# Final sums of a mixture-of-experts block: four neighbouring tokens to a partition

## The diff under test

In a group of n tiles (n is 4, or 3 in the last group) partition p now holds the n neighbouring tokens n p to n p + n - 1 of the group. The load has one piece of 8 KB for each partition, the store one of 2 KB (6 KB and 1.5 KB in the last group). So that the products give the same tokens, both take as weights every n-th column of the group's columns, from column k on. The moving operands, the number and size of the products, the buffers and the waits are as they were; the turning of `combine` into `combT` and its copy too.

```diff
-                for t in group(j):
-                    at_t = slice((t - j * CT) * 128, (t - j * CT + 1) * 128)
-                    nc.tensor.matmul(bank[j % 2][:, at_t], hT[:, t * 128:(t + 1) * 128], ident[:, :], start=True, stop=False)
-
-                    last = nc.tensor.matmul(bank[j % 2][:, at_t], combT[j % 2][:, at_t], b2_rows[:, :], start=False, stop=True)
+                n = len(group(j))
+                for k in range(n):
+                    at_k = slice(k * 128, (k + 1) * 128)
+                    every = slice(k, n * 128, n)
+                    nc.tensor.matmul(bank[j % 2][:, at_k], hT[:, j * CT * 128:(j * CT + n) * 128][:, every], ident[:, :],
+                                     start=True, stop=False)
+                    last = nc.tensor.matmul(bank[j % 2][:, at_k], combT[j % 2][:, every], b2_rows[:, :], start=False, stop=True)
                 last.then_inc(y_mm, 1)
...
                 sp.dma_start(z_in[j % ZR][:, 0:n, :, :].rearrange("p t k d -> p t (k d)"),
-                             choices[j * CT * 128:(j * CT + n) * 128, :].rearrange("(t p) c -> p t c", p=128)).then_inc(z_got[j % ZR], 16)
+                             choices[j * CT * 128:(j * CT + n) * 128, :].rearrange("(p t) c -> p t c", p=128)).then_inc(z_got[j % ZR], 16)
...
-                sp.dma_start(out_rows[j * CT * 128:(j * CT + n) * 128, :].rearrange("(t p) d -> p t d", p=128),
+                sp.dma_start(out_rows[j * CT * 128:(j * CT + n) * 128, :].rearrange("(p t) d -> p t d", p=128),
                              obuf[j % OR][:, 0:n, :]).then_inc(y_out[j % OR], 16)
```

## What the kernel has to compute

```python
x = hidden_states.reshape(-1, h)                   # 9088 x 128, after the layer norm
top_v, top_i = top_k(softmax(x @ gate_w.T), 4)
top_v = softmax(top_v)
combine = einsum('tk,tke->te', top_v, one_hot(top_i, 16))
routed = 0
for e in range(16):
    routed = routed + combine[:, e:e + 1] * mlp(x, re_w1[e], re_b1[e], re_w2[e], re_b2[e])
shared = (mlp(x, shared 0) + mlp(x, shared 1)) / 2
h = h + routed + shared
```

## Where the time went without the edit

| what | value |
|---|---|
| median of 3 runs | 2216.81 us (2206.25 to 2229.76) |
| the profiled execution | 2212.43 us, span 2210.6 us |
| PE busy | 1958.9 us (89%) |
| VectorE (DVE) / ScalarE (ACT) / GpSimd (POOL) busy | 63% / 61% / 65% |
| mean granted TensorE clock | 0.959 of full |
| loads `xT<-routed_rows`, 17 whole ones | 1024 KB each, median 7.4 us from issue to landing |
| stores `out_dram<-xT`, 17 whole ones | 256 KB each, median 4.9 us |
| the last stage, from its first load | 2139.1 us to the end of the span |

### Its profile

One profiled execution on the slowest core, in us unless ns is written; L12 is line 12 of the kernel. 1 busy time (PEld: TensorE's weight loads), 2 busy tenths in 40 slices (PEclk: granted clock), 3 DMA queues, 4 the chain that ended last, 5 costly groups with the idle time before them and its releaser, 6 DMA issues.

```text
span 2210.6 us, 68183 instructions
## 1 busy us (share of the span) xinstructions
PE 1958.9 (89%) x19314; PEld 1689.2 (76%) x19314; DVE 1392.0 (63%) x6228; ACT 1353.4 (61%) x4719; POOL 1443.6 (65%) x2220
## 2 busy tenths in 40 slices
PE   4988998999999999999968787876999999999985
PEld 4777776777777777777757666665999999999984
DVE  5777426777777777777754545453666666666655
ACT  3545326888888787888855555553555555555541
POOL 6777436777777777777746677776565656656554
PEclk7999879999999999999988999998999999999999
DMA  8899699960000000000011111111222222222249
GB/s 182 171 178 175 148 422 419 421 207 0 0 0 0 0 0 0 0 0 0 0 56 43 46 53 51 49 50 50 64 67 69 67 67 69 67 67 69 68 140 325
DMA packets 159489, 213.40 MB, mean 97 GB/s; under 512 B 28400, under 2 KB 128556, under 8 KB 149804
## 3 DMA queue, kind: packets, MB, share of 16 engines
q1 hardware_dynamic: 140166, 172.54, 26.5%
q0 software_dynamic: 18944, 38.60, 5.4%
q10 hardware_dynamic: 320, 1.54, 0.3%
HBM read 91.62 MB, written 120.98 MB: 96 GB/s over the span
## 4 chain that ended last, share of the span: by engine, by line
PE 58%; DVE 25%; issue 7%; DMA 3%; POOL 2%; ACT 2%; DVEq 1%; SPq 0%; POOLq 0%; ACTq 0%
PE bank L1593 12%; PE bank L1612 12%; PE bank L581 6%; DVE work L1077 5%; DVE region L1077 4%; PE bank L877 4%; PE bank L866 4%; PE bank L1307 3%; DVE region L1091 3%; PE bank L813 3%; PE bank L1317 3%; PE bank L803 2%; PE bank L859 2%; ACT xT L1358 2%; DMA xT<-routed_rows 2%
## 5 line engine op out<-in xcount | busy, mean ns | idle before, releaser
L1672 POOL DMA_INDIRECT routed_rows<-xT x300 | 350.8, 1169 | 245.2 <-DVE xT L1659 156.6
L1622 ACT ACTIVATE xT<-bank,xT 128x128 f32<-128x128 f32 x1200 | 343.2, 369 | 256.5 <-PE bank L1593 256.5
L1539 POOL DMA_INDIRECT slot_rows<-xT,work x284 | 275.8, 971 | 133.9 <-issue 81.3
L1635 DVE COPY xT<-region 128x1028 f32 x302 | 213.7, 708 | 222.1 <-issue 202.9
L1593 PE MATMUL bank<-xT 128*128 128x128 f32 x2408 | 333.3, 282 | 0.0
L1612 PE MATMUL bank<-xT 128*128 128x128 f32 x2400 | 317.8, 275 | 0.0
L1593 PEld LDWEIGHTS bank<-xT 128*128 128x128 f32 x2408 | 293.4, 192 | 9.5
L1612 PEld LDWEIGHTS bank<-xT 128*128 128x128 f32 x2400 | 292.9, 192 | 0.0
L954 POOL TENSOR_SCALAR work<-work 128x128 f32<-128x128 f32 x528 | 186.5, 382 | 85.5 <-DVE work L1083 85.5
L954 POOL TENSOR_SCALAR region<-region,work 128x128 f32<-128x128 f32 x512 | 180.9, 382 | 78.2 <-DVE work L1083 78.2
L1016 ACT ACTIVATE work<-work 128x128 f32<-128x128 f32 x528 | 204.4, 393 | 16.1 <-DVE work L1077 16.1
(11 more groups left out here) (261 smaller groups left out, 4306.3 us busy)
## 6 DMA issues: line engine op xcount, KB each, us to landing
slot_rows<-region SPq DMA_DIRECT2D x73, 1040.0 KB, 23.4
region<-in_x_dram SPq DMA_DIRECT2D x192, 196.0 KB
xT<-slot_rows SPq DMA_DIRECT2D x302, 65.0 KB
xT<-routed_rows SPq DMA_DIRECT2D x17, 1024.0 KB, 7.4
region<-in_L_ffn_re_w_dram SPq DMA_DIRECT2D x32, 256.0 KB, 5.8
routed_rows<-xT POOLq DMA_INDIRECT x300
slot_rows<-xT,work POOLq DMA_INDIRECT x284, 2.3
out_dram<-xT SPq DMA_DIRECT2D x17, 256.0 KB, 4.9
```

The source lines that it names most:

```text
L1539: nc.gpsimd.indirect_dma_start(slot_rows, bass.IndirectOffsetOnAxis(ap=send_to[q][:, j, k:k + 1], axis=0), send[q][:, j, k, :], None).then ...
L1622: nc.scalar.activation(act_r[u % 2][:, k, :], bank[2 + u % 2][:, k * 128:(k + 1) * 128], ACT.Gelu, bias=tile_w[u % 3][:, 2 * HIDDEN + k:2 ...
L1635: nc.vector.tensor_copy(tile_w[c % 3].unsqueeze(1), expert_w[:, bass.ds(e, 1), :]).then_inc(w_ready, 1)
L1672: nc.gpsimd.indirect_dma_start(routed_rows, bass.IndirectOffsetOnAxis(ap=y_to[u], axis=0), y_row[u], None).then_inc(y_sent[u], 16)
```

## A guess before measuring

The DMA engines were taken as the last stage's limit, with the compute engines keeping up. Larger pieces would save 0.27 us in each of about 17 groups: 2216.8 minus 4.6, or 2212 us, range 2202 to 2222 us.

## Measured

Run time stayed within half a per cent, up by 0.46%.

| | before | after |
|---|---|---|
| median of 20 runs each | 2213.28 us (2206.25 to 2229.76) | 2225.99 us (2212.65 to 2236.51) |
| ratio after / before | | 1.0046, 95% interval 1.0027 to 1.0065 |
| last stage in the profile, first load's issue to the end | 71.5 us (from 2139.1) | 81.6 us (from 2149.6) |
| first store's issue to the last one's, 17 steps | 56.6 us, 3.33 each | 67.6 us, 3.98 each |
| PE busy in 40 us of it (2160 to 2200) | 27.8 us | 40.0 us |

The ratio is worth 10 us (the two medians lie 12.7 us apart), and the stage is 10.1 us longer. The two profiled spans differ by 20.6 us, but the other 10.5 us had been lost before the stage began, in code that the change leaves as it was. Single executions of one kernel spread over more than 20 us, so only the stage's own length is read from a profile here.

The account below looks back on a forecast made before the run.

Parts of the forecast that it names:

- a DMA period of 3.4 us: Last stage: DMA engines set the pace, one group's store 3.38 us after the other, while PE needs 2.6 us.
- the strongest rival: PE's weight loads in the last stage: at 628 ns per strided load, 5.6 us a group, end 38 us later; chance 0.04.
- the large fill: Fill of slot_rows, nearest rows for large pieces: 7,953 packets carry 58.90 MB, 7.4 KB each, at 421 GB/s.
- the 4.6 us forecast: Last stage: large pieces remove 0.27 us from each of about 17 groups, 4.6 us in all.
- a DMA queue at 106.8%: Last stage, 2155 to 2200 us: the hardware queue's packets fill 106.8% of sixteen engines at 383 GB/s, taken as the limit.

## Afterwards

### Why the prediction was wrong

**The main cause: loading the weights from every fourth column made TensorE the limit of the last stage.** The prediction had TensorE finish a group in 2.6 us, as before, under a DMA period of 3.4 us, and so out of the way. With the change a product of the final sums takes 0.467 us instead of 0.222. A group is then 8 x 0.467 + 0.44 us for turning the combine weights, 4.17 us, and the trace shows the stores 4.16 us apart. From 2160 to 2200 us the engine was busy for all of the 40 us, at the full granted clock (1.00), where it had been busy for 27.8 us before, and its three kinds of products are 89% of the chain that ended last in the stage. With the strided weights alone, and loads and stores as before, the kernel was slower by 0.34% (0.12 to 0.56) and the stage 82.1 us long; with the whole change it was 0.46% (0.27 to 0.65) and 81.6 us; before the stage took 71.5 us. With only half of the products strided (ScalarE writing the turned combine weights in the right order), the ratio was 0.9990 (0.9969 to 1.0011). The forecast was 0.2% faster, the outcome 0.46% slower.

**The step that failed** is the judgement on the strongest rival. The prediction did name strided weight loads as the way to a slower kernel, but gave slower by over 1% a chance of 4% and the effect nothing in the sum, because "the 157 ns look like a fixed cost": the set-up's loads of 32 columns, 112 bytes apart, took 157 ns each. That row could not carry it. A record's length is not the pitch at which records follow each other: the plain loads have 201 ns in a record and a pitch of 111, and of those set-up loads 147 come in 5.88 us, one every 40 ns, so about four of them run side by side. Nor does a load of 32 columns tell what one of 128 costs. The rival that the prediction worked out against this, 628 ns a load and 5.6 us a group, was wrong in two places: 628 ns stretches the record's length fourfold, where the pitch came out at 233 ns; and eight times a load counts one load for each product, though the rows before have 142 loads for 71 tiles, two for each. The two errors pull opposite ways, and so 5.6 us is not further from the measured 4.17. The measured price is 0.467 - 0.222 = 0.245 us more for each product.

**What sets that price.** One product, two weight loads of 128 columns in float32, took, by the distance from column to column:

| distance | 16-byte lines touched by 128 columns | us a product | ns a line |
|---|---|---|---|
| 4 bytes | 32 | 0.222 | (not set by the lines) |
| 8 bytes | 64 | 0.235 | 3.7 |
| 12 bytes | 96 | 0.35 | 3.6 |
| 16 bytes | 128 | 0.467 | 3.6 |

From 8 bytes on the price grows with the lines touched, 3.6 to 3.7 ns each for the two loads. At 4 bytes the same price would be 0.117 us, an estimate from the table, and something else holds the product at 0.222: the products that turn the combine weights, with only 16 columns as weights, also come no faster than every 0.11 us for their one record, as the plain products do for each of their two. In the table the time grows with the bytes from first to last column just as it does with the lines. The trace before tells the two apart: the set-up's loads of 32 columns, 112 bytes apart, span 3.4 KB, for which a price by bytes (0.467 us for 2 KB and two loads, so 0.11 us a KB and load) would want 0.4 us each, and the longest of their records is 178 ns; by lines it is 32 times 1.8 ns, or 58 ns. But they ran side by side, and distances over 16 bytes with 128 columns were not tried.

The Trainium skill, SBUF — State Buffer, Door 1: The DMA port swizzle, says that SBUF has lines of 16 bytes and that an engine needs at least two hits on each to read at full rate; the trace agrees, with 0.235 us at two hits and 0.467 at one. The same place says that one can stride four float32 values for free, and there the measurement differs: that distance made a product take 0.467 us instead of 0.222.

The price is not paid in TensorE's clock. At the start of the stage, where the engine comes from 6.6 us without work and the granted clock stands at 0.50 of full (its lower level, 1.2 GHz), a strided product took 0.467 us as well (four from 2153.45 to 2155.32), where a plain one of the kernel before took 0.43 there and 0.222 at full clock.

**The size of the gain came out in the profile, but not in this loop.** The prediction had 0.27 us less per group, from 3.38 us to 3.11 at the 421 GB/s of the large fill. With neighbouring columns as weights and a fourth load buffer, groups came every 3.09 us at 417 GB/s and the stage took 65.5 us; small pieces with the fourth buffer took 69.7 us. So pieces of 8 KB and 2 KB are worth 4.2 us of the stage, beside the 4.6 us forecast. The times of these two kernels, 2207.09 and 2207.65 us, are too close to confirm it (0.9957 and 0.9965 of before, each to within 0.2%). With the three buffers that the kernel has it did not show in the profile: large pieces with neighbouring columns took 76.2 us there. Their groups came in steps of 3.15, 3.04 and 4.47 us, since each load waits for the store three groups before it, and that one for a load (7.5 to 8.5 us), GpSimd's sum (1.79), VectorE's last sum (0.70) and the store's issue (0.34). The prediction had taken a DMA queue at 106.8% for a limit with nothing beside it; the loop of three buffers stood right behind it. The chain of the kernel before runs through that same loop, one turn of three groups in 10.14 us (loads issued at 2161.30 and 2171.44), 3.38 us a group. With small pieces it was hardly the limit: a fourth buffer left the groups 3.3 to 3.4 us apart.

**What adds up.** From 71.5 to 81.6 us: the first store is issued 9.2 us after the first load instead of 8.3, the 17 steps take 67.6 us instead of 56.6, and from the last store's issue to the end it is 4.7 us instead of 6.5.

**What stays open.** With large pieces, neighbouring columns and three buffers the timed ratio was 0.9968 (0.9944 to 0.9992), a small gain at most, while the one profiled stage was 4.7 us longer than before. The stages with every second column as weights (75.9 us) and with half of the products strided (75.8 us) repeat the profile's side, so it is no stray execution. With a fourth buffer and small pieces the times gained 7.7 us and the profiled stage 1.8. Either the profiled executions have a longer stage than the others, or the rest of the kernel was shorter in the timed ones; neither was shown. The size of the loss depends on this: beside large pieces with plain weights the profiles put 5.4 us on the strided weights, the times about 17 (1.0046 against 0.9968). It does not touch the main cause, since with the old transfers strided weights alone made both the times (0.34%) and the stage (10.6 us) longer.

### What to carry to other kernels

A layout that lengthens the pieces of a DMA moves the stride somewhere else. Before it goes into the weights of float32 products, count the 16-byte lines: neighbours and every second value were nearly free here, every third took half as long again and every fourth doubled the product; further apart is not measured. Where an operand is copied anyway, let the copy put it in order: with ScalarE writing the combine weights in the order of the products, the loss was gone. And when DMA engines are made faster, look at the loop of buffers next: in the profiles the larger pieces shortened the stage (by 4.2 us) only beside a fourth buffer, and in the times the fourth buffer alone had 0.35% of the 0.43% that both brought.

### What the runs showed of the hardware that had not been expected

- A product of 128 x 128 float32 with every fourth column as weights took 0.467 us, with every third 0.35, with every second 0.235, with neighbouring ones 0.222, all at full granted clock. At half of it every fourth column still took 0.467, and neighbouring ones 0.43.
- The length of a weight-load record understated what a stride costs: means of 211, 216 and 325 ns, for columns 4, 8 and 16 bytes apart, stand for pitches of 111, 118 and 233 ns.
- With loads and stores mixed, the DMA engines moved 390 GB/s at 107% in pieces of 2 KB and 512 B (394 with four buffers), and 417 GB/s at 101% in pieces of 8 KB and 2 KB (four buffers). The busy share alone did not tell how much more could be had.
- In the profiles, larger pieces made a stage longer (76.2 us beside 71.5) as long as three buffers fed it, and shorter (65.5 beside 69.7) with four.
